# Order of the first loads and of VectorE's first work in a transformer block on eight cores

## The diff under test

The constants are loaded in two parts: `const` keeps the identity, the head rows and the signs (133 columns), `causal` takes the two causal masks (256 columns). The queue's order becomes x of the first sequence, const, first weights, causal, x of the second sequence. VectorE normalises the first sequence ahead of the mask casts, and these stand behind x's low part. VectorE takes the low part of the key weights and GpSimd that of the query weights, which now waits for VectorE's. TensorE waits for each half's low part by itself, and two filler counts differ. The second layer's weights' low parts on GpSimd change places.

```diff
-CONST = dict(ident=P, causal_qk=P, cap=P, head_rows=HG, signs=1)
+CONST = dict(ident=P, head_rows=HG, signs=1)
+CAUSAL = dict(causal_qk=P, cap=P)
...
         sp.dma_start(S["X"][:, 0:2, :], tiles[:, 0:2, :]).then_inc(S["x0_in_sem"], 16)
+        sp.dma_start(S["const_in"][:], const).then_inc(S["const_in_sem"], 16)
         sp.dma_start(S["wa_in"][:], wa).then_inc(S["wa_in_sem"], 16)
-        sp.dma_start(S["const_in"][:], const).then_inc(S["const_in_sem"], 16)
+        sp.dma_start(S["causal_in"][:], causal).then_inc(S["causal_in_sem"], 16)
...
-    def low_parts(engine, ph, which):
+    def low_parts(engine, ph, which, behind=0):
         engine.wait_ge(S["high_" + ph], 1)
+        wait(engine, S["low_" + ph], behind)
...
         dve.tensor_copy(S["ident_h"][:], S["const"]["ident"])
-        dve.tensor_copy(S["causal_h"][:], S["const"]["causal_qk"].unsqueeze(1).broadcast_to([P, HG, P])).then_inc(S["consts_h"], 1)
+        dve.wait_ge(S["causal_in_sem"], 16)
+        dve.tensor_copy(S["causal_h"][:], S["causal"]["causal_qk"].unsqueeze(1).broadcast_to([P, HG, P])).then_inc(S["consts_h"], 1)
...
                 pe.wait_ge(S["high_" + phase(B)], 1)
-                pe.wait_ge(S["low_" + phase(B)], 2)
...
         for n in (1, 0):
             part = banks[n][0:SL, n * T:(n + 1) * T]
+            if g == 0 and b == 0:
+                pe.wait_ge(S["low_" + phase(B)], 2 - n)
...
         pe.wait_ge(S["busy_ready"], 1)
-        busy(6, 11)
+        busy(6, 13)
         att.turn_x(0, att.MX[2])
-        busy(6, 3)
+        busy(6, 2)
         att.make_qk(0, 0, banks[0])
...
         dve.wait_ge(S["x0_in_sem"], 16)
         ln.sums(before_norm(0, 0), 0)
         ln.moments(before_norm(0, 0))
+        norm_before(0, 0)
+        pre.low_parts(dve, "a", (1,))
+        att.low_x(0, att.MX[2])
         pre.masks()
-        norm_before(0, 0)
-        pre.low_parts(dve, "a", (0,))
+        att.low_parts(0, 0, banks[0], (1,))
+        att.mask_k_dve(0, 0)
+        att.low_parts(0, 0, banks[0], (0,))
         dve.wait_ge(S["x1_in_sem"], 16)
         ln.sums(before_norm(0, 1), 1)
         ln.moments(before_norm(0, 1))
-        att.low_x(0, att.MX[2])
-        first_units(0)
+        att.low_parts(0, 1, banks[1])
+        maxima(0, 0)
...
-        pre.low_parts(pool, "a", (1,))
+        pre.low_parts(pool, "a", (0,), 1)
```

## What the kernel has to compute

```python
x = x + attn_a(layernorm(x), w_qkv, w_out)      # causal, 16 heads of 8, T = 256, D = 128
x = x + ffn(layernorm(x), ...)                  # gates and three coupling cycles
x = x + attn_b(layernorm(x), gamma, beta, ...)  # all keys, with biases
x = x + ffn(layernorm(x), ...)

def attn_a(x, w_qkv, w_out):
    q, k, v = split(x @ w_qkv.T)                # per head below
    att = where(causal, q @ k.T / sqrt(8), -inf)
    return (softmax(att) @ v) @ w_out.T
```

## Baseline

| | |
|---|---|
| time, median of 3 | 162.05 us (161.8 to 162.1) |
| profiled execution's own time | 162.6 us |
| its span, core 0 (the slowest) | 160.8 us |
| spans of cores 0 to 7 | 160.8, 159.0, 156.5, 159.5, 159.6, 159.5, 159.9, 160.1 us |
| mean granted clock of cores 0 to 7 | 0.978, 0.966, 0.998, 0.967, 0.959, 0.966, 0.967, 0.970 |
| busy on core 0 | TensorE 88%, VectorE 69%, ScalarE 58%, GpSimd 30% |
| first root of GpSimd, and first cast of the masks (identity), core 0 | 5.60 to 6.32 us, and 0.23 us |
| chain that ended last | TensorE 62%, VectorE 19%, ScalarE 9%, DMA 3% |

### Its profile

The page is one execution under the profiler, slowest core; times in us unless marked ns, Lnnn a source line. Parts: engine busy times, 40 slices in busy tenths (PEclk is TensorE's granted clock), DMA queues, the critical chain, the costliest instruction groups (busy, mean ns, idle before and its releaser), DMA issues.

```text
span 160.8 us, 2770 instructions; the slowest of 8 cores (156.5 to 160.8 us)
## 1 busy us (share of the span) xinstructions
PE 141.4 (88%) x959; PEld 89.4 (56%) x959; DVE 111.0 (69%) x310; ACT 92.6 (58%) x221; POOL 47.7 (30%) x89
## 2 busy tenths in 40 slices
PE   6579997999999878899994986999999899889980
PEld 2156675677656555365552764877766546446320
DVE  5675969558775436687689998587996704766682
ACT  8215296768875753451574572787886784445230
POOL 7411046476634770501000133033360130040000
PEclk9999999999999999999999598799999999999999
DMA  5720000000000000000000000000000000000101
GB/s 89 219 83 0 0 0 0 4 2 8 0 0 0 0 4 0 0 4 0 0 0 2 0 0 4 0 0 0 0 6 0 0 4 0 2 0 0 37 0 33
DMA packets 1678, 2.01 MB, mean 13 GB/s; under 512 B 128, under 2 KB 1280, under 8 KB 1664
## 3 DMA queue, kind: packets, MB, share of 16 engines
q1 hardware_dynamic: 1664, 1.83, 4.4%
HBM read 1.57 MB, written 0.26 MB: 11 GB/s over the span
## 4 chain that ended last, share of the span: by engine, by line
PE 62%; DVE 19%; ACT 9%; issue 4%; DMA 3%; POOL 1%; SPq 1%; DVEq 0%
PE ps L222 8%; PE ps L412 7%; PE ps L361 7%; PE ps L393 6%; DVE rmax L569 5%; PE ps L374 4%; DMA const_in<-const 3%; ACT probs L494 3%; PE ps L735 2%; PE ps L779 2%; PE ps L390 2%; PE ps L765 2%; PE ps L330 2%; PE ps L331 2%; PE ps L334 2%
## 5 line engine op out<-in xcount | busy, mean ns | idle before, releaser
L494 ACT ACTIVATE probs<-ps 128x384 f32<-128x384 f32 (+1 forms) x64 | 33.4, 542 | 16.0 <-PE ps L393 8.0
L569 DVE TENSOR_REDUCE rmax<-ps 128x2 f32<-128x512 f32 (+1 forms) x56 | 36.6, 686 | 8.5 <-PE ps L365 4.7
L222 PE MATMUL ps<-zeros_h 128*128 128x512 bf16 x103 | 33.0, 428 | 1.4 <-POOL zeros_h L155 1.4
L646 POOL TENSOR_TENSOR km<-qk,const_in 96x512 fp32r<-96x512 f32 (+1 forms) x13 | 16.0, 1234 | 35.5 <-DVE qk L550 18.5
L361 PE MATMUL ps<-km,qk 96*128 96x512 f32 x56 | 23.4, 470 | 0.6 <-ACT km L478 0.3
L256 POOL TENSOR_TENSOR rstd<-veps,minus_half 128x2 f32<-128x2 f32 x8 | 5.7, 717 | 49.5 <-DVE veps L251 49.4
L412 PE MATMUL ps<-probs,vx 128*32 128x256 f32 (+1 forms) x256 | 17.8, 358 | 1.0 <-DVE probs L585 1.0
L393 PE MATMUL ps<-qk,km 128*128 128x256 f32 x64 | 14.9, 334 | 0.7 <-ACT probs L494 0.7
L393 PEld LDWEIGHTS ps<-qk,km 128*128 128x128 f32 x64 | 11.6, 214 | 5.9 <-issue 2.3
L222 PEld LDWEIGHTS ps<-zeros_h 128*128 128x128 bf16 x103 | 9.2, 108 | 9.6 <-issue 5.0
L374 PE MATMUL ps<-const_in,mw 128*32 128x128 f32 x64 | 10.0, 279 | 4.1 <-DVE mw L577 4.0
(11 more groups left out here) (132 smaller groups left out, 260.2 us busy)
## 6 DMA issues: line engine op xcount, KB each, us to landing
wf_in<-weights_f SPq DMA_DIRECT2D x1, 436.0 KB, 6.6
wb_in<-weights_b SPq DMA_DIRECT2D x1, 389.0 KB, 7.0
X<-x_in SPq DMA_DIRECT2D x2, 128.0 KB, 3.9
wa_in<-weights_a SPq DMA_DIRECT2D x1, 256.0 KB, 4.7
y_out<-X SPq DMA_DIRECT2D x2, 128.0 KB, 1.9
const_in<-const SPq DMA_DIRECT2D x1, 194.5 KB, 5.2
```

The source lines that it names most:

```text
L222: nc.tensor.matmul(S["ps"][0:rows, bank, :], S["zeros_h"][:, 0:rows], S["zeros_h"][:], start=True, stop=True)
L494: act.activation(probs[:, u % 2, i, 0:cols], ST[i % 2][:, 0:cols], ACT.Exp, scale=scale).then_inc(S["ex"], 1)
L569: dve.reduce_max(rmax[:, u % 2, t, heads], MX[n % 3][:, 0:cols].rearrange("p (i k) -> p i k", k=keys), AX).then_inc(S["red"], 1)
L646: pool.tensor_tensor(km[0:SL, g, 0:n, :], qk[0:SL, g, 1, :].bitcast(F32).unsqueeze(1).broadcast_to([SL, n, T]), S["const"]["head_rows"][0: ...
```

## Expected

The prediction took one chain through all engines in the first 18 us, and TensorE's slow clock, as the bound. Its terms, 1.7 + 0.4 + 1.8 - 0.8 = 3.1 us, led to 159.1 us, range 157.5 to 161.0.

## On the chip

Faster: a run takes 1.6% less time than it did.

The changed kernel took 159.53 us (159.28 to 159.62, 4 runs) against 162.07 us (161.8 to 162.35), a ratio of 0.9839 with a 95% interval of 0.9817 to 0.986: 2.5 us faster.

The account below looks back on a forecast made before the run.

Parts of the forecast that it names:

- The transposes were to start 1.7 us earlier on core 0: First 18 us: x normalised near 6.9 us, ahead of the casts, so transposes follow the fillers without a gap, 1.7 us earlier.
- The identity's load: Ahead of the transposes: constants' load, 194.5 KB, third in the queue, ends at 6.93 us; casts and normalising follow it.
- One filler fewer: Behind the first transposes on TensorE: one filler matmul fewer takes 0.4 us more off.
- The clock was to give 1.8 us on core 0: TensorE's faster clock coming sooner, as on core 2, whose third head group's projections start 2.97 us earlier: 1.77 us of it.
- most cores were to behave like the one that was already fast: Without a gap ahead of the transposes, most cores were expected to behave as core 2, whose gap was 1.68 us.
- the fillers were to run to 7.1 us at the slow clock: TensorE ahead of the transposes: thirteen fillers instead of eleven end near 7.1 us; eleven took 4.88 us from 1.37 us.
- The casts behind x's low part were to give back 0.8 us: VectorE leads to the first maxima; casts before the key's low part keep 0.8 of 1.4 us on the path.
- the forecast's reasons for a slower kernel: Near 162.8 us if casts and second image's sums delay VectorE beyond the earlier start, clock no sooner; slower: chance 0.09.
- Nearly all was to reach the end: Later units wait mostly on TensorE, so nearly all the gain reaches the end; one late-warming core would set the time.
- the sum of 3.1 us: Total gain: 1.7 (transposes) + 0.4 (filler) + 1.8 (clock) - 0.8 (casts) = 3.1 us.

## Afterwards

### Why the prediction was right, and where its steps missed

The 2.5 us come from the first 20 us of the kernel, from two causes of about equal size: TensorE runs at 2.4 GHz behind the first transposes on all eight cores, and these transposes start earlier, because VectorE normalises x right behind GpSimd's root (at 6.35 us), no longer behind the mask casts and beside GpSimd's low part. On the kernel before, five more fillers (matmuls on zeros) ahead of the transposes and nothing else brought 1.36 us (160.74 us): TensorE then ran at 2.4 GHz behind the transposes on all eight cores. The change with 7 fillers instead of 13 kept the early transposes and lost the clock for a while on every core, and was 1.15 us faster than before (160.95 us). The sum, 2.51 us, is the gain that was measured. What TensorE's separate waits for the two halves of the weights' low parts, and the exchange of these halves between VectorE and GpSimd, bring by themselves was not tried. The forecast of 159.1 us (157.5 to 161.0) was for the right reasons in the main; its terms came out as follows.

**The transposes were to start 1.7 us earlier on core 0, near 7.1 us.** They start at 7.01 or 7.02 us on all cores; on core 0 that is 1.86 us earlier, over all cores 1.20 us (mean 8.21 us before). (From 8.88 to the 7.1 us that the forecast worked out is 1.8 us; it wrote 1.7.) What the forecast did not see is that part of the delay was no wait for a load. On every core one of VectorE's two casts and its normalising was stretched by GpSimd's low part running beside it: on core 0 one cast took 1.22 us, against 0.42 us when GpSimd was held back until x was normalised. On the kernel before, that hold alone cut the way from the first cast to the transposes from 1.69-1.93 us to 1.13 us and the time to 161.33 us. The Trainium skill's page "SBUF — State Buffer", in "Who interferes with whom", says that VectorE's casts and tensor_scalar operations, in a mode that takes the port pair shared with GpSimd, contend with it, and that the one issued later fully blocks. The trace agrees: the cast issued at 7.09 us, behind GpSimd's start at 6.95 us, takes 1.22 us instead of 0.42 us, and on core 1 the normalising (a tensor_scalar) takes 1.28 us instead of 0.60 us.

**The identity's load was named as what the chain waits for.** It was, in the old order, in which the casts stood ahead of the normalising. But the load's place in the queue was not the cure: with the weights' load put back ahead of the small constants', the transposes start at 7.01 or 7.02 us all the same and the time is 159.28 us. What is left as the cure is the order of the work on VectorE and GpSimd; the load's split was not undone by itself, but in the old order the whole load had landed by 7.03 us on every core of three traces.

**One filler fewer was to save 0.4 us.** This was priced at the slow clock, and as if the fillers were what the first projection waits for. At the fast clock it saves nothing that shows. The first projection starts 0.91 us behind the transposes with two fillers between them (7.92 - 7.01, changed kernel, core 7) and with three (9.54 - 8.63, kernel before with 16 fillers ahead, core 0); ScalarE's high part of x, which it needs, ends at 7.87 us in the first case and at 9.48 us in the second.

**The clock was to give 1.8 us on core 0, and most cores were to behave like the one that was already fast.** With more fillers alone, core 0 goes from 11.42 us between transposes and first exponential (20.30 - 8.88) to 9.64 us (18.27 - 8.63): 1.78 us, as forecast. All eight cores are fast after the change, and the spread of the first exponential falls from 2.97 us (17.33 to 20.30) to 0.24 us. The reason was partly off: the fillers were to run to 7.1 us at the slow clock, without a gap. Instead the clock rises while they run, the 13 take 4.36 to 5.47 us, and an idle of 0.18 to 1.29 us is left, which did not lower the clock again. The Trainium skill's page "TensorE: Matmul & The Clock Gate", in "What's actually happening", says that "the default state is throttled, and activity releases the throttle"; the trace agrees, the first fillers taking 0.43 us each on every core before the clock rises.

**The casts behind x's low part were to give back 0.8 us.** Less the filler's 0.4 us, that is 0.4 us to be lost; some 0.3 us are. With all cores at the fast clock, the way from the transposes to the first exponential is 9.91 to 10.16 us after the change and 9.64 to 9.66 us in the kernel before with 16 fillers. The engine was named rightly, the instructions were not. (The second sequence's sums stood only among the forecast's reasons for a slower kernel.) The casts were sized from a row that GpSimd had stretched (1.14 us in the chain). Behind the change they take 0.22 and 0.42 us on core 7 and end at 9.13 us, before ScalarE has the key's high part ready at 9.16 us:

```profile
8.57 0.22 DVE L207 CAST ident_h<-const_in 128x128 bf16<-128x128 f32 x1
8.71 0.42 DVE L209 CAST causal_h<-causal_in 128x512 bf16<-128x512 f32 x1
9.19 0.42 DVE L553 TENSOR_TENSOR qk<-ps,qk 32x256 fp32r<-32x256 f32 x1
...
10.74 0.49 DVE L242 BATCH_NORM_STATS2 stats<-X 128x6 f32<-128x128 f32 x2
11.26 0.25 DVE L249 BATCH_NORM_AGGREGATE mv<-stats 128x2 f32<-128x6 f32 x2
11.54 0.17 DVE L255 TENSOR_SCALAR veps<-mv 128x2 f32<-128x2 f32 x1
11.74 0.87 DVE L553 TENSOR_TENSOR qk<-ps,qk 32x256 fp32r<-32x256 f32 x2
12.64 1.89 DVE L574 TENSOR_REDUCE rmax<-ps 128x4 f32<-128x512 f32 x3
```

The key's low part (9.19 us) comes 2.18 us behind the transposes; in the kernel before with 16 fillers, on core 0, it comes 2.48 us behind them (11.11 - 8.63). So up to there the new order is 0.3 us ahead. Then the second sequence's statistics, which the old order had ahead of x's low part, hold VectorE from 10.74 to 11.71 us, and its queue runs without idle to the first maxima. These come 5.63 us behind the transposes, against 5.35 us (13.98 - 8.63). No run moved the statistics alone. The casts cost time only where GpSimd's part runs beside them again: on core 1 the first takes 0.48 us, the key's low part starts at 9.43 us, and the first exponential comes 0.24 us later than on core 7.

**Nearly all was to reach the end.** It did: from the first exponential on, cores that lose the clock once more late in the kernel need 140.1 to 140.8 us in both kernels, those that do not 139.1 to 139.4 us. That the sum of 3.1 us equals the difference of the profiled spans (160.8 - 157.7) is partly luck. From core 0 before to core 7 after, the earlier start brings 1.86 us and the clock 1.78 us, 0.28 us are given back, and another 0.3 us goes behind the first exponential (140.5 against 140.8 us). The two missed terms, the filler's 0.4 us and the casts' 0.8 us, had opposite signs and hid each other. The median fell by 2.5 us only, as the profiled execution of before, at 162.6 us, was 0.5 us above its median; the forecast took core 0 of that one execution for the typical slowest core.

### What to carry to other kernels

The start phase on these eight cores was as slow as the core whose TensorE stayed longest at its slow clock: compare the rate of equal matmuls across cores, and try more fillers alone before anything is reordered. Before a VectorE row is taken as a price, look for GpSimd work beside it, since the row may hold a wait that goes away when either of them moves. When a chain ends in a load, see whether what stands behind the load needs it at all.

### What was not expected of the hardware

On cores 0 and 7 before, the granted clock in the profile does not show the slow start. Busy time and granted clock of core 0 before, from 8 to 18 us (columns: stretch, length, busy us and instructions of TensorE, its weight loads, VectorE, ScalarE, GpSimd, then the clock, the DMA share and GB/s):

```profile
8.00:18.00 10.00, 9.12 (x39) 5.89 (x39) 7.00 (x21) 3.82 (x11) 1.76 (x3) 1.00 0.09 35
```

It reads 1.00, while 256-column projections follow each other every 0.21 us, which is 1.2 GHz. Only the distance of equal matmuls told it there; on five cores whose TensorE had been fast at the transposes and then fell to 1.2 GHz, the same stretch reads 0.83.

The length of the idle stretch alone did not tell whether the clock would hold: in the kernel before, 2.15 us behind 16 fillers left it at 2.4 GHz (core 0), 1.98 us behind 11 did not (core 4), and with GpSimd held back 1.35 us behind 11 did not either (core 6). The change of clock can come late both ways. In the changed kernel with 7 fillers, these took 3.17 us on core 0 as on every core, and yet the transposes behind 2.48 us of idle ran fast there (0.44 us, against 0.69 us on the other cores), before the clock fell near 8.4 us. On core 4 before, it fell only after the idle had ended, with TensorE at work:

```profile
8.23 0.44 PE L306 MATMUL ps<-const_in,xn 128*128 128x128 f32 x2 [1.98 <-DVE xn L262]
...
9.33 0.28 PE L331 MATMUL ps<-xh,wqkla 128*96 128x256 f32 x1
9.90 0.44 PE L334 MATMUL ps<-xl,wqkha 128*96 128x256 f32 x1 [0.29 <-DVE xl L532]
10.14 0.41 PE L330 MATMUL ps<-xh,wqkha 128*96 128x256 f32 x1
10.36 0.41 PE L331 MATMUL ps<-xh,wqkla 128*96 128x256 f32 x1
```

A second loss of clock remains in both kernels: from 84 to 104 us most cores show a mean granted clock of 0.83, which holds stretches at 0.50 (1.2 GHz; 90 to 92 us on core 0 before) among others at 1.00, and they take about 1 us longer from the first exponential to the end than the cores without it (140.1 to 140.8 against 139.1 to 139.4 us). Its cause was not looked into.
